# A graph network's last layer computed as (A x) W, with the product made transposed

### What does this kernel compute?

```python
x = layernorm(x + elu(gate * f_hom + (1 - gate) * f_het))   # layer 0: gated
x = layernorm(x + leaky_relu(taps over adj_norm powers))    # layer 1: a chain of three products
x = layernorm(x + elu(gate * f_hom + (1 - gate) * f_het))   # layer 2: gated
support = einsum('bni,io->bno', x, weight)                  # layer 3, the last one
out = einsum('bnm,bmo->bno', adj, support)
x = layernorm(x + out + bias)
```

### Which lines change?

In the last layer the product with the adjacency comes first. x is split in its natural layout (`part`), without transposes, into f_hi and f_lo. The product is made transposed: x is the stationary operand and the adjacency the moving one, in four units per graph, each a whole PSUM bank of 512 columns. A unit is split into xt_hi and xt_lo, the buffers that held the transposed x, and then goes through the weights, whose result is read out as the layer's output. The order of units and tiles is written out for every engine. The other layers are as before.

```diff
+UNITS = (((0, 4, (0,)), (0, 4, (1,)), (4, 8, (0,)), (4, 8, (1,))),
+         ((0, 4, (0,)), (0, 4, (1,)), (4, 6, (0, 1)), (6, 8, (0, 1))))
+UNITS_BEFORE = ((2, 2, 2, 2, 4, 4, 4, 4), (2, 2, 2, 2, 3, 3, 4, 4))
...
+        out_banks = x_ps + [logit_ps, turn_ps[0][:, :, :].rearrange("p k n -> p (k n)"),
+                            turn_ps[1][:, :, :].rearrange("p k n -> p (k n)")]
...
-                        if stage == step.last_stage and 3 <= t < 3 + PAIRS and after:
+                        if stage == step.last_stage and 3 <= t < 3 + PAIRS and after.layer != LAST:
                             turn(after, t - 3)
...
+            def unit(step, i, general):
...
+                for k in chunks:
+                    at = (k - chunks[0]) * width
+                    for m in range(T):
+                        if i == 0 and m % 2 == 0:
+                            pe.wait_ge(dve_part.sem, dve_part.at(step, m // 2 + 1))
+                        for part in (f_hi, f_lo):
+                            f = part[:, f_buffer(step, 0), m, k * P:(k + 1) * P]
+                            block = adj[step.slot][:, m, first * P:end * P]
...
+                            last = nc.tensor.matmul(unit_bank(step, i)[:, at:at + width], f, block,
+                                                    start=(m == 0 and part is f_hi),
+                                                    stop=(m == T - 1 and part is f_lo))
+                last.then_inc(pe_unit.sem, 1)
...
+            def through_last_weight(step, t):
+                pe.wait_ge(dve_unit.sem, dve_unit.at(step, UNITS_BEFORE[step.slot][t]))
...
+                if n >= len(out_banks):
+                    pe.wait_ge(dve_last.sem, dve_last.at(FINAL[0], n - len(out_banks) + 1))
...
+                for n, (z_part, w_part, k) in enumerate(parts):
+                    last = nc.tensor.matmul(out_bank(step, t), z_part[:, k, tile], w_part[:, k, FIRST_PLACE[LAST], :],
+                                            start=n == 0, stop=n == len(parts) - 1)
+                last.then_inc(pe_x.sem, 1)
...
+            def last_layer(general):
+                one, two = FINAL
+                for i in range(3):
+                    unit(one, i, general)
+                for t in range(T // 2):
+                    through_last_weight(one, t)
+                unit(one, 3, general)
+                unit(two, 0, general)
+                for t in range(T // 2, T):
+                    through_last_weight(one, t)
+                unit(two, 1, general)
+                unit(two, 2, general)
+                for t in range(T // 2):
+                    through_last_weight(two, t)
+                unit(two, 3, general)
+                for t in range(T // 2, T):
+                    through_last_weight(two, t)
...
+            def unit(step, i):
+                dve.wait_ge(act_unit.sem, act_unit.at(step, i + 1))
+                nc.vector.tensor_tensor(unit_of(xt_lo, step, i), unit_source(step, i),
+                                        unit_of(xt_hi, step, i).bitcast(F32), ALU.subtract).then_inc(dve_unit.sem, 1)
...
+            done, one, two = FRONT[-1], FINAL[0], FINAL[1]
+            residual(done, 2)
+            part(two, 0)
+            residual(done, 3)
+            unit(one, 0)
+            part(two, 1)
+            unit(one, 1)
+            part(two, 2)
+            part(two, 3)
+            unit(one, 2)
+            read_out(one, range(0, 4))
+            unit(one, 3)
+            unit(two, 0)
+            read_out(one, range(4, 8))
+            unit(two, 1)
+            unit(two, 2)
+            read_out(two, range(0, 4))
+            unit(two, 3)
+            read_out(two, range(4, 8))
```

More of the change, by code:

```diff
@@ L110 @@
 STEPS = [Step(place) for place in range(len(ORDER))]
+FRONT = STEPS[:LAST * SLOTS]
+FINAL = STEPS[LAST * SLOTS:]
+UNITS = (((0, 4, (0,)), (0, 4, (1,)), (4, 8, (0,)), (4, 8, (1,))),
+         ((0, 4, (0,)), (0, 4, (1,)), (4, 6, (0, 1)), (6, 8, (0, 1))))
+UNITS_BEFORE = ((2, 2, 2, 2, 4, 4, 4, 4), (2, 2, 2, 2, 3, 3, 4, 4))
 class Signal:
@@ L229, in gated @@
             return {layer: n for layer in GATED}
-        f_counts = {layer: products_in(layer) * T for layer in range(LAYERS)}
+        f_counts = {layer: products_in(layer) * T for layer in range(LAST)}
+        turned_counts = {layer: PAIRS for layer in range(LAST)}
         start = {0: 1}
-        pe_turned = signal("pe_turned", every(PAIRS))
+        pe_turned = signal("pe_turned", turned_counts)
         pe_x = signal("pe_x", every(T))
@@ L239, in gnn_stack @@
         pe_marks = signal("pe_marks", start)
+        pe_unit = signal("pe_unit", {LAST: len(UNITS[0])})
+        act_unit = signal("act_unit", {LAST: len(UNITS[0])})
+        dve_unit = signal("dve_unit", {LAST: len(UNITS[0])})
+        act_part = signal("act_part", {LAST: PAIRS})
+        dve_part = signal("dve_part", {LAST: PAIRS})
         pe_begun = signal("pe_begun", start)
-        act_xt_hi = signal("act_xt_hi", every(PAIRS))
+        act_xt_hi = signal("act_xt_hi", turned_counts)
         act_f_hi = signal("act_f_hi", f_counts)
@@ L255, in gnn_stack @@
         dve_inv = signal("dve_inv", {CHAIN: 1})
-        dve_xt = signal("dve_xt", every(PAIRS))
+        dve_xt = signal("dve_xt", turned_counts)
         dve_logit = signal("dve_logit", gated(T))
@@ L303, in logit_bank, with unit_bank, unit_of, unit_source @@
             return (logit_ps, idle_bank(step, 2))[t % 2][:, 0:D]
+        def unit_bank(step, i):
+            return product_ps[(product_number(FINAL[0], 0, 0) + step.slot * len(UNITS[0]) + i) % PRODUCT_BANKS]
+        def unit_of(tensor, step, i):
+            first, end, chunks = UNITS[step.slot][i]
+            return tensor[:, chunks[0]:chunks[-1] + 1, first * P:end * P]
+        def unit_source(step, i):
+            return unit_bank(step, i)[:, :].rearrange("p (k n) -> p k n", k=len(UNITS[step.slot][i][2]))
+        out_banks = x_ps + [logit_ps, turn_ps[0][:, :, :].rearrange("p k n -> p (k n)"),
+                            turn_ps[1][:, :, :].rearrange("p k n -> p (k n)")]
+        def out_bank(step, t):
+            return out_banks[(step.slot * T + t) % len(out_banks)][:, 0:D]
         def y_buffer(step, u):
@@ L555, in give_up_begun @@
                     nc.tensor.matmul(product_bank(step, 0, t), xt_hi[:, 0, 0:P], xt_hi[:, 0, 0:D], start=False, stop=True)
+            def unit(step, i, general):
+                if step.slot == 0 and i < PRODUCT_BANKS:
+                    done = FRONT[-1]
+                    pe.wait_ge(dve_last.sem, dve_last.at(done, T - PRODUCT_BANKS + i + 1))
+                else:
+                    pe.wait_ge(dve_unit.sem, dve_unit.at(step, i + 1 - PRODUCT_BANKS))
+                first, end, chunks = UNITS[step.slot][i]
+                width = (end - first) * P
+                for k in chunks:
[6 more added lines that the diff above has]
+                            block = adj[step.slot][:, m, first * P:end * P]
+                            if general:
+                                block, f = block.bitcast(F32), f.bitcast(F32)
+                            last = nc.tensor.matmul(unit_bank(step, i)[:, at:at + width], f, block,
+                                                    start=(m == 0 and part is f_hi),
+                                                    stop=(m == T - 1 and part is f_lo))
+                last.then_inc(pe_unit.sem, 1)
@@ new lines, in through_last_weight @@
+            def through_last_weight(step, t):
+                pe.wait_ge(dve_unit.sem, dve_unit.at(step, UNITS_BEFORE[step.slot][t]))
+                n = step.slot * T + t
+                if n == 0:
+                    pe.wait_ge(w_lo_made, MATRICES - 1)
+                    pe.wait_ge(dve_f.sem, dve_f.at(FRONT[-1], T))
+                    pe.wait_ge(dve_logit.sem, dve_logit.at(FRONT[-1], T))
+                    pe.wait_ge(dve_xt.sem, dve_xt.at(FRONT[-1], PAIRS))
+                if n >= len(out_banks):
+                    pe.wait_ge(dve_last.sem, dve_last.at(FINAL[0], n - len(out_banks) + 1))
+                tile = slice(t * P, (t + 1) * P)
+                parts = [(z_part, w_part, k) for k in range(K)
+                         for z_part, w_part in ((xt_hi, w_hi), (xt_hi, w_lo), (xt_lo, w_hi))]
+                for n, (z_part, w_part, k) in enumerate(parts):
+                    last = nc.tensor.matmul(out_bank(step, t), z_part[:, k, tile], w_part[:, k, FIRST_PLACE[LAST], :],
+                                            start=n == 0, stop=n == len(parts) - 1)
+                last.then_inc(pe_x.sem, 1)
@@ L560, in from_second_product @@
                 product(STEPS[1], 0, general, begun=None if general else True)
-                for step in STEPS[2:]:
+                for step in FRONT[2:]:
                     before_products(step)
@@ L564, in from_second_product @@
                         product(step, stage, general)
+                last_layer(general)
             before_products(STEPS[0])
@@ L587, in turned, with part @@
```

(114 more changed lines are left out.)

### Where does the old version spend its time?

The page is one execution under the profiler, slowest core; times in us unless marked ns, Lnnn a source line. Parts: engine busy times, 40 slices in busy tenths (PEclk is TensorE's granted clock), DMA queues, the critical chain, the costliest instruction groups (busy, mean ns, idle before and its releaser), DMA issues.

```text
span 323.7 us, 6065 instructions; the slowest of 8 cores (319.7 to 323.7 us)
## 1 busy us (share of the span) xinstructions
PE 298.9 (92%) x2244; PEld 283.9 (88%) x2244; DVE 219.6 (68%) x481; ACT 152.3 (47%) x335; POOL 144.0 (44%) x246
## 2 busy tenths in 40 slices
PE   2799998989879899999999999999999999999991
PEld 1677896869779899999999999989998999999991
DVE  0669299869897875458765437694789379976452
ACT  2669359881475353114532202474368426633522
POOL 0236947249638700005850001469235924763642
PEclk9999999999999999999999999999999999999997
DMA  7999999980000000000000000000000000000131
GB/s 217 260 328 287 287 350 316 319 281 6 1 2 3 0 2 0 2 0 2 1 2 0 2 0 2 0 4 0 2 0 3 0 2 1 2 0 0 79 120 70
DMA packets 6849, 23.90 MB, mean 74 GB/s; under 512 B 672, under 2 KB 1056, under 8 KB 6560
## 3 DMA queue, kind: packets, MB, share of 16 engines
q1 hardware_dynamic: 4608, 15.08, 14.9%
q0 software_dynamic: 2208, 8.39, 8.7%
HBM read 21.37 MB, written 2.10 MB: 72 GB/s over the span
## 4 chain that ended last, share of the span: by engine, by line
PE 58%; DVE 13%; DMA 12%; POOL 8%; issue 5%; ACT 2%; SPq 1%; DVEq 0%; POOLq 0%; ACTq 0%
PE product_ps L526 41%; DMA stage_adj<-in_adj_rows 8%; PE x_ps L459 7%; DMA adj<-in_adj_t 4%; PE product_ps L459 3%; PE turn_ps L416 3%; DVE y L905 2%; PE product_ps L473 2%; PE logit_ps L473 2%; POOL side L1032 2%; DVE y L901 2%; DVE xt_lo L814 1%; DVE mixed L872 1%; PE logit_ps L459 1%; DVE f_lo L829 1%
## 5 line engine op out<-in xcount | busy, mean ns | idle before, releaser
L526 PE MATMUL product_ps<-f_hi,adj 128*128 128x256 f32 x768 | 190.0, 288 | 3.4 <-DVE side L843 1.1
L526 PE MATMUL product_ps<-f_lo,adj 128*128 128x256 f32 x768 | 186.2, 283 | 0.0
L526 PEld LDWEIGHTS product_ps<-f_hi,adj 128*128 128x128 f32 x768 | 147.0, 191 | 5.9 <-DVE mixed L872 1.6
L526 PEld LDWEIGHTS product_ps<-f_lo,adj 128*128 128x128 f32 x768 | 147.2, 192 | 0.0
L1042 POOL TENSOR_SCALAR rstd<-mean_var 128x2 f32<-128x2 f32 x32 | 8.3, 259 | 128.0 <-DVE mean_var L924 127.2
L658 ACT ACTIVATE x<-y,shift,rstd 128x256 f32<-128x256 f32 x63 | 34.1, 594 | 37.0 <-POOL shift L1048 37.0
L586 ACT ACTIVATE xt_hi<-turn_ps 128x512 fp32r<-128x512 f32 x32 | 18.8, 595 | 61.2 <-PE turn_ps L416 61.2
L829 DVE SCALAR_TENSOR_TENSOR f_lo<-product_ps,norms,f_hi 128x256 fp32r<-128x256 f32 x40 | 19.2, 479 | 25.2 <-ACT f_hi L742 25.0
L459 PE MATMUL x_ps<-w_hi,xt_hi 128*128 128x512 f32 (+1 forms) x80 | 29.4, 368 | 3.7 <-DVE w_lo L930 3.1
L742 ACT ACTIVATE f_hi<-product_ps,norms 128x256 fp32r<-128x256 f32 x32 | 14.5, 472 | 34.9 <-PE product_ps L526 34.9
L814 DVE TENSOR_TENSOR xt_lo<-turn_ps,xt_hi 128x512 fp32r<-128x512 f32 x32 | 21.8, 685 | 11.0 <-ACT xt_hi L586 11.0
(11 more groups left out here) (94 smaller groups left out, 518.6 us busy)
## 6 DMA issues: line engine op xcount, KB each, us to landing
stage_adj<-in_adj_rows SPq DMA_DIRECT2D x16, 512.0 KB, 11.1
adj<-in_adj_t POOLq DMA_DIRECT2D x8, 512.0 KB, 9.6
adj<-in_adj_t POOLq DMA_DIRECT2D x2, 2048.0 KB, 18.3
x<-in_x SPq DMA_DIRECT2D x4, 512.0 KB, 7.5
stage_adj<-in_weights SPq DMA_DIRECT2D x1, 1024.0 KB, 5.0
out<-x SPq DMA_DIRECT2D x1, 1024.0 KB, 4.2
out<-x SPq DMA_DIRECT2D x3, 256.0 KB, 2.3
gate<-in_weights SPq DMA_DIRECT2D x1, 512.0 KB, 6.8
```

The lines of the kernel that those rows point to most:

```text
L526: last = nc.tensor.matmul(product_bank(step, stage, t), block, f, start=(m == 0 and part is f_hi), stop=(m == T - 1 and part is f_lo))
```

### What were the times without the change?

| what | value |
|---|---|
| time, median of 3 | 325.62 us (324.7 to 325.72) |
| profiled execution | 325.48 us, span of its slowest core 323.7 us |
| TensorE matmul busy | 298.9 us (92%), 2244 instructions |
| VectorE, ScalarE, GpSimd busy | 219.6 us, 152.3 us, 144.0 us |
| transposes (L416), all layers | 128 |
| xt_hi copy from PSUM, 128x512 (L586, ScalarE) | 595 ns each |
| xt_lo subtraction, 128x512 (L814, VectorE) | 685 ns each |
| granted TensorE clock, all cores | 0.994 to 0.997 |

### What was expected?

The prediction took TensorE to bound the kernel's end: -3.4 us (transposes), -0.6 us (wide matmuls) and +1.5 us (longer end) sum to -2.5 us, some -0.8%. It forecast 323.0 us, range 321.4 to 325.3 us.

### Did it help?

Change in run time: -0.45%.

The changed kernel takes 323.6 us (median) against 325.62 us; the ratio is 0.9955, with a 95% interval of 0.9937 to 0.9973. That is faster by 0.9 to 2.1 us, inside the stated range, and less than the sum of -2.5 us.

What follows compares the result with a forecast made beforehand.

Steps and rivals of the forecast that it cites:

- the transposes: Last layer: removing 32 transposes from TensorE, 0.43 us for four, saves about 3.4 us.
- wide matmuls: Product: 96 pairs of 256-wide matmuls become single 512-wide ones, 0.23 us against 0.24 us for two, about 0.6 us less.
- the end: Behind the last matmul: VectorE reads four tiles at about 1.1 us each, ends some 2.8 us behind TensorE, 1.5 us more.
- TensorE bounds the end: From 245 us on: TensorE's waits total 0.3 us, so TensorE work removed and work added behind the last matmul count.
- stay off the path in the middle: Between second graph's last gate and first use of a split product: three product units (11 us) hide new copies and subtractions.
- strongest rival: VectorE's queue holds TensorE 4 us in the middle, the end another 1 us: about 328 us; slower by over 0.3%: 0.10.

### Why was the prediction right in the time and wrong in one step?

The forecast was 323.0 us, from -3.4 us for the transposes, -0.6 us for wide matmuls and +1.5 us at the end; measured were 323.6 us and a ratio of 0.9955 (0.9937 to 0.9973). In the stretch from the second graph's layer-2 product to the last normalising, the sum was -2.13 us (65.11 to 62.98 us). The main cause of the gain is 16 transposes fewer on TensorE where it sets the pace, and wider matmuls. The main cause of its being no larger is a wait of TensorE for VectorE, 1.6 us beyond its pace, where the kernel before lost 0.46 us in all. That the time came within 0.6 us of the forecast is in part luck: the sum had no term for this wait, and the wide matmuls and the end were each some 0.6 us better than forecast (table below).

| term | forecast | measured, us |
|---|---|---|
| first graph's 16 transposes | -1.7 | -1.73 on TensorE, and all of it lost in the wait |
| second graph's 16 transposes | -1.7 | -1.75 |
| 96 wide matmuls for 192 narrow ones | -0.6 | -1.15 |
| waits of TensorE in the middle | 0 | +1.5 (1.95 against 0.46) |
| from the last matmul to the last normalising | +1.5 | +0.88 (4.01 against 3.13) |
| sum | -2.5 | -2.25 by the terms, -2.13 in the stretch |

The 0.1 us between the two sums is the start behind the wait: the first matmul there has 0.22 us to the next one (285.77 to 285.99 us) in place of 0.12 us.

- **That TensorE bounds the end** held only behind the first tile through the last weight. With the second graph's 16 transposes put back there the stretch took 64.73 us, 1.75 us more. With the first graph's 16 put back in layer 2 it took 62.99 us, as without them: VectorE's subtraction came no later, and the wait shrank by what the product grew.
- **The step that failed** was that the new copies and subtractions "stay off the path in the middle", since three product units (11 us) stand between. The time was there, but not in VectorE's queue: it was 3 us behind TensorE when layer 2 ended (last tile read at 275.70 us, product ended at 272.75 us) and had two residuals with statistics (3.0 and 2.6 us) ahead of the subtraction at 285.02 us. The forecast had named such a wait only as its strongest rival, at 4 us; it came at 1.6 us. The order was the fault, not the load. With ScalarE's copy alone moved forward the stretch took 62.53 us. With the subtraction moved ahead of the last residual, and ScalarE's copies ahead of the normalisings throughout, it took 61.26 us and the kernel 0.9887 of the one before, with no work taken away.
- The Trainium skill, "TensorE: Matmul & The Clock Gate", section "Architectural detail: the array is 16× 32×32, not 1× 128×128", states that ScalarE's and VectorE's queues are strictly first in, first out. These runs agree: 1.72 us came from order alone.
- **The wide matmuls** were sized too small. The forecast set 0.23 us for a wide one, from a stretch of weights, against 0.24 us for two narrow ones; by these rounded figures 96 pairs save 0.96 us, and not the 0.6 us of the sum. In the product it is 0.2275 us (7.28 us for 32) against 0.12 us for a narrow one (3.85 us for 32), so 0.0125 us for each pair made one. In sum: 41.55 us of last layer without waits (41.89 less 0.34 of wait, with the queues reordered throughout) against 42.70 us (44.89 less 0.46 of wait and 1.73 of transposes).
- The Trainium skill, "TensorE: Matmul & The Clock Gate", section "Wait — 56ns, not 53.3ns?", gives a fixed cost of some 2.5 ns for each matmul beside its columns; the measurement decides here, and by it the fixed part is about 12.5 ns (2 x 0.12 less 0.2275 us).
- **The end** was right in kind and too large. The forecast took 1.1 us for each tile that VectorE reads; the rows that it names for this show one tile alone, 1.3 us from its read to its statistics (317.24 to 318.53 us). Measured, VectorE ends 2.2 us behind the last matmul, not 2.8 us, since a pair of tiles takes it 1.96 us (314.55 to 316.51 us) and not 2.2 us. With the statistics of two of the four tiles left out, the distance from the last matmul to the last normalising fell from 4.01 to 3.20 us.
- **What stays open:** the kernel's gain (0.45%, interval 0.27 to 0.63%) is smaller than what the stretch gives (2.13 us, 0.65%). Ahead of the stretch the two profiles differ by 1.2 us on the mean, all of it by the first matmul of layer 1, while the cores of one profile start the stretch 4.0 us (before) and 5.4 us (after) apart. Two things in the record point to a small cost there. All seven profiles of kernels with the change start the stretch later (254.3 to 255.2 us, means of the cores) than the one profile of the kernel before (253.2 us). And all five kernels timed against it in several runs gained less, or lost more, than their stretch gives, by 0.2 to 0.8 us. The cause stays open: there is one profile of the kernel before, and no run was made on it.

### What carries over to other kernels?

Work taken off the bounding engine is time only where that engine does not soon wait for another: look for the next wait behind the place, and at how far the releasing engine lags there, not only at its busy share. In an order written by hand, put what the bounding engine waits for ahead of what only a later stage wants, on every engine of the chain; half a reordering made the kernel slower than none. The end of a kernel lengthens when its last stage yields tiles faster (0.72 us) than their reader takes them (0.98 us).

### What did the runs show of the hardware that was not expected?

- With VectorE's order changed and ScalarE's changed in part, a wait of TensorE of 2.7 us was followed on seven cores by a lower granted clock. On the slowest core it was 0.58 over the next 4 us: part of it at 1.2 GHz, where twelve 256-wide matmuls took 2.65 us in place of 1.44 us. That core's wait (total, times, longest), and the piece of its chain behind it (start us, us, what):

```profile
PE turn_ps L627 <- DVE xt_lo L965: 2.7, 1, 2.7
```

```profile
307.62 2.65 PE turn_ps L627 x12
```

  On the eighth core the wait was 2.6 us and the clock stayed at 1.00; TensorE waited 0.7 us once more later, and its stretch was 0.8 us shorter (64.88 us against 65.65 to 65.68 us). The wait of the changed kernel (1.5 us idle) left the clock at 1.00.
- GpSimd and VectorE slowed each other. Two rows of GpSimd's timeline in the changed kernel, the first beside the residual and its statistics on VectorE, the second while VectorE read a tile from PSUM and made statistics:

```profile
281.30 1.14 POOL L1224 TENSOR_TENSOR rstd<-rstd,minus_half 128x2 f32<-128x2 f32 x1
...
292.37 0.71 POOL L1224 TENSOR_TENSOR rstd<-rstd,minus_half 128x2 f32<-128x2 f32 x1
```

  The same small operation took 1.14 and 0.71 us; VectorE's residual took 1.11 us at 277.54 us, while GpSimd added the bias, and 0.69 us at 281.17 us, beside GpSimd's small operations. On the eight cores together this step of the residual never took over 0.75 us in the 64 cases without GpSimd beside it, and took over 0.9 us in 48 of the 64 cases with it. The Trainium skill, "GPSIMD Engine Reference", section "1. Specifications", says that GpSimd shares its SBUF interfaces with VectorE, with contention where VectorE reads two inputs from SBUF; the residual does, and the trace agrees. Ahead of the wait two of VectorE's instructions ran slow in this way (1.11 in place of 0.69 us at 277.54 us, 1.12 in place of 0.68 us at 283.53 us), so by an estimate from these rows up to 0.86 us of the wait may come of it; no run took GpSimd's work away.
